# A vision tower with routed experts on one core: new slots, the last chunk by tiles, six chunks' scores centred two tiles at a time

### Which function is being tuned?

```python
h = patches(x, 8) @ W.T + b + pos_embed                  # (4, 1024, 64)
# attention over 31 neighbours at distance 2, 8 heads of 8
q, k, v = split(layernorm(h) @ w_qkv + b_qkv)
attn = softmax(einsum('blhd,blkhd->blhk', q, k[:, nbr]) * 8 ** -0.5)
h = h + einsum('blhk,blkhd->blhd', attn, v[:, nbr]) @ w_proj + b_proj
# 16 experts, the best 2 of each token
y = layernorm(h)
top, idx = top_k(softmax(y @ gate_w + gate_b), 2); top = top / top.sum()
hidden = silu(einsum('bsd,edh->bseh', y, w1)) * einsum('bsd,edh->bseh', y, w2)
h = h + einsum('bseo,bse->bso', einsum('bseh,eho->bseo', hidden, w3), one_hot(idx) * top)
```

### What was edited?

All tables of slots are new, and those that place pages, scatters and gathers, below (the tables of PE, ACT, DVE, POOL and SP have two rows, for steps below 9 and from 9 on; the row for steps below 9 is shown). The two banks `b_t` and `b_y` become neighbours, so that tiles 0 and 1, and 2 and 3, of a chunk's scores each lie in two adjoining banks; for chunks 0 to 5 one maximum and one subtraction cover two tiles. The last chunk is weighed, added and stored by tiles, with a semaphore for each tile's gathers. A wait for `ends_kept` moves from the end of `find_slots` to its users.

```diff
 PE_AT = (
-    dict(score=(2, 8, 11, 20), turn_attn=9, project=16, turn_xn1=17, turn_probs=(30, 34, 39, 41), qk=30,
-         apply_probs=(31, 43, 45, 54), v=35, turn_x2=52, logits=60, patches=53, embed=63, rank=62,
-         turn_page_ids=10),
+    dict(score=(0, 1, 8, 14), turn_attn=2, project=11, turn_xn1=13, turn_probs=(16, 22, 34, 36), qk=14,
+         apply_probs=(25, 39, 51, 56), v=21, turn_x2=44, logits=48, patches=45, embed=51, rank=60, turn_page_ids=3),
...
 ACT_AT = (
-    dict(attn=6, exp=(8, 30), xn1=17, probs=(23, 40, 43, 56), qk=26, exp_top=4, v=(53, 54), x2=58, patches=63),
+    dict(attn=0, exp=(8, 29), xn1=7, probs=(28, 30, 31, 44), qk=20, exp_top=27, v=(30, 36), x2=45, patches=51),
...
 DVE_AT = (
-    dict(centre=(7, 25, 29, 38), count_pages=4, page_ids=17, add_attention=31, stats2=34, weigh_top=34, split_x2=43,
-         divide=51, pick_top=53, place_top=53, tokens=58, stats1=61, route=53),
+    dict(centre=(5, 10, 16, 19), count_pages=7, page_ids=8, add_attention=11, stats2=17, weigh_top=63, split_x2=19,
+         divide=44, pick_top=22, place_top=42, tokens=33, stats1=56, route=62),
...
 POOL_AT = (
-    dict(normalise2=4, normalise1=52),
+    dict(normalise2=24, normalise1=56),
...
 SP_AT = (
-    dict(patches=58, keys=58),
+    dict(patches=58, keys=44),
...
-ZERO_AT = ((4, 13), (6, 13), (5, 13))
-QUAD_AT = dict(turn=0, copy=5, up=6, silu=14, gate=14, flip=24, take=29, down=33, hand=35, store=58)
+ZERO_AT = ((4, 3), (6, 8), (8, 10))
+QUAD_AT = dict(turn=1, copy=7, up=16, silu=22, gate=23, flip=35, take=36, down=42, hand=45, store=76)
...
-QUADS_FROM = ((8, 56, 14), (11, 8, 19), (14, 44, 18))
-SCATTERS_FROM = ((5, 24, 6), (7, 26, 4), (8, 55, 7), (10, 40, 19), (12, 35, 16))
-GATHERS_FROM = ((12, 4, 12), (14, 62, 6), (18, 33, 4))
-COMBINE_AFTER = 18
+QUADS_FROM = ((8, 36, 21), (11, 11, 11), (16, 63, 21))
+SCATTERS_FROM = ((5, 12, 10), (7, 25, 8), (9, 4, 7), (10, 36, 14), (14, 33, 17))
+GATHERS_FROM = ((16, 0, 1), (16, 47, 6), (19, 50, 5))
+COMBINE_AFTER = 59
+PAIR_AT = 1
...
-HI_AT = ((2, 6), (3, 2))
-LOW_AT = ((2, 23), (3, 20))
+HI_AT = ((2, 5), (2, 20))
+LOW_AT = ((2, 30), (2, 34))
...
-        b_t, b_h, b_y = bank("b_t"), bank("b_h", 2), bank("b_y")
+        b_h, b_ty = bank("b_h", 2), bank("b_ty", 2)
+        b_t, b_y = b_ty[:, 0:512], b_ty[:, 512:1024]
...
+                    for t in range(TILES):
+                        sp.wait_ge(result_made, c + 1 + t)
+                        sp.dma_start(rows[:, t], result[:, c % 2, t]).then_inc(stored[c % 2], 16)
...
-                ).then_inc(gathered[c % 3], 16)
+                ).then_inc(last_taken[t] if c == CHUNKS - 1 else gathered[c % 3], 16)
...
+            def centre_pair(c, half):
+                n = TILES * c + 2 * half
+                src = (b_h, b_ty)[half][:].rearrange("p (t s) -> p t s", t=2)[:, :, 0:H * SPAN].rearrange(
+                    "p t (h k) -> p t h k", h=H)
+                pair = slice(2 * half, 2 * half + 2)
+                dve.wait_ge(scored, n + 2)
+                nc.vector.tensor_reduce(smax[:, pair], src, AX_X, ALU.max).then_inc(maxed, 2)
+                if half == 0:
+                    wait(dve, p_turned, n)
+                dve.wait_ge(maxed, n + 2)
+                nc.vector.tensor_tensor(probs[:, pair, :, 0:SPAN], src,
+                                        smax[:, pair].unsqueeze(3).to_broadcast([128, 2, H, SPAN]),
+                                        ALU.subtract).then_inc(centred, 2)
+
             def centre(c, t):
+                if c < EARLY:
+                    if t % 2 == PAIR_AT:
+                        centre_pair(c, t // 2)
+                    return
...
             def find_slots(b):
+                wait(dve, ends_kept, b)
...
-                dve.wait_ge(ends_kept, b + 1)
...
             def count_pages(group):
                 n, runs = pages_of(group), batches_in(GROUPS[group])
+                dve.wait_ge(ends_kept, batch_of(GROUPS[group][-1]) + 1)
...
+            def combine_last(c):
+                dve.wait_ge(weighed, batch_of(c) + 1)
+                wait(dve, taken_added, c)
+                wait(dve, result_made, c)
+                wait(dve, stored[c % 2], 16 * (c // 2))
+                for t in range(TILES):
+                    at = place_of(c)[0] + t
+                    dve.wait_ge(last_taken[t], 32)
+                    nc.vector.tensor_tensor(taken_w[:, t], taken[:, c % 3, t],
+                                            top_w[:, batch_of(c), at].unsqueeze(2).to_broadcast([128, 2, E]),
+                                            ALU.mult).then_inc(weighted, 1)
+                    dve.wait_ge(weighted, c + 1 + t)
+                    nc.vector.tensor_tensor(taken_sum[:, t], taken_w[:, t, 0], taken_w[:, t, 1],
+                                            ALU.add).then_inc(taken_added, 1)
+                    dve.wait_ge(taken_added, c + 1 + t)
+                    nc.vector.tensor_tensor(result[:, c % 2, t], taken_sum[:, t], resid[:, c, t],
+                                            ALU.add).then_inc(result_made, 1)
```

More of the change, by code:

```diff
@@ L21 @@
 PE_AT = (
-    dict(score=(2, 8, 11, 20), turn_attn=9, project=16, turn_xn1=17, turn_probs=(30, 34, 39, 41), qk=30,
-         apply_probs=(31, 43, 45, 54), v=35, turn_x2=52, logits=60, patches=53, embed=63, rank=62,
-         turn_page_ids=10),
-    dict(score=(0, 5, 13, 20), turn_attn=5, project=27, turn_xn1=34, turn_probs=(24, 31, 44, 48), qk=25,
-         apply_probs=(44, 46, 48, 53), v=18, turn_x2=47, logits=53, patches=51, embed=55, rank=60,
-         turn_page_ids=25))
+    dict(score=(0, 1, 8, 14), turn_attn=2, project=11, turn_xn1=13, turn_probs=(16, 22, 34, 36), qk=14,
+         apply_probs=(25, 39, 51, 56), v=21, turn_x2=44, logits=48, patches=45, embed=51, rank=60, turn_page_ids=3),
@@ L28 @@
+    dict(score=(5, 8, 11, 16), turn_attn=3, project=17, turn_xn1=22, turn_probs=(23, 29, 34, 38), qk=20,
+         apply_probs=(31, 45, 48, 52), v=6, turn_x2=45, logits=49, patches=24, embed=0, rank=58, turn_page_ids=16))
 ACT_AT = (
-    dict(attn=6, exp=(8, 30), xn1=17, probs=(23, 40, 43, 56), qk=26, exp_top=4, v=(53, 54), x2=58, patches=63),
-    dict(attn=18, exp=(18, 29), xn1=33, probs=(46, 48, 49, 58), qk=46, exp_top=10, v=(18, 22), x2=54, patches=32))
+    dict(attn=0, exp=(8, 29), xn1=7, probs=(28, 30, 31, 44), qk=20, exp_top=27, v=(30, 36), x2=45, patches=51),
@@ L31 @@
+    dict(attn=12, exp=(17, 23), xn1=27, probs=(17, 36, 38, 45), qk=14, exp_top=2, v=(1, 19), x2=38, patches=39))
 DVE_AT = (
-    dict(centre=(7, 25, 29, 38), count_pages=4, page_ids=17, add_attention=31, stats2=34, weigh_top=34, split_x2=43,
-         divide=51, pick_top=53, place_top=53, tokens=58, stats1=61, route=53),
-    dict(centre=(8, 9, 14, 16), count_pages=11, page_ids=23, add_attention=28, stats2=31, weigh_top=48, split_x2=45,
-         divide=57, pick_top=58, place_top=60, tokens=4, stats1=18, route=62))
+    dict(centre=(5, 10, 16, 19), count_pages=7, page_ids=8, add_attention=11, stats2=17, weigh_top=63, split_x2=19,
+         divide=44, pick_top=22, place_top=42, tokens=33, stats1=56, route=62),
@@ L36 @@
+    dict(centre=(0, 9, 15, 17), count_pages=4, page_ids=17, add_attention=20, stats2=29, weigh_top=36, split_x2=45,
+         divide=58, pick_top=50, place_top=57, tokens=3, stats1=15, route=63))
 POOL_AT = (
-    dict(normalise2=4, normalise1=52),
-    dict(normalise2=37, normalise1=53))
+    dict(normalise2=24, normalise1=56),
+    dict(normalise2=36, normalise1=25))
 SP_AT = (
-    dict(patches=58, keys=58),
-    dict(patches=13, keys=36))
-ZERO_AT = ((4, 13), (6, 13), (5, 13))
-QUAD_AT = dict(turn=0, copy=5, up=6, silu=14, gate=14, flip=24, take=29, down=33, hand=35, store=58)
+    dict(patches=58, keys=44),
@@ L46 @@
+    dict(patches=63, keys=60))
+ZERO_AT = ((4, 3), (6, 8), (8, 10))
+QUAD_AT = dict(turn=1, copy=7, up=16, silu=22, gate=23, flip=35, take=36, down=42, hand=45, store=76)
 GROUPS = ((0, 1), (2, 3, 4, 5), (6, 7))
@@ L296, in vit_tower @@
         stored = [sem("stored0"), sem("stored1")]
+        last_taken = [sem(f"last_taken{t}") for t in range(TILES)]
         LNS = 3
@@ L397, in store @@
             def store(c):
-                sp.wait_ge(result_made, c + 1)
-                sp.dma_start(out[c // 2].rearrange("(t p g) e -> g p t e", t=TILES, g=2)[c % 2],
-                             result[:, c % 2]).then_inc(stored[c % 2], 16)
+                rows = out[c // 2].rearrange("(t p g) e -> g p t e", t=TILES, g=2)[c % 2]
+                if c < CHUNKS - 1:
+                    sp.wait_ge(result_made, c + 1)
+                    sp.dma_start(rows, result[:, c % 2]).then_inc(stored[c % 2], 16)
+                else:
+                    for t in range(TILES):
+                        sp.wait_ge(result_made, c + 1 + t)
+                        sp.dma_start(rows[:, t], result[:, c % 2, t]).then_inc(stored[c % 2], 16)
             sp.wait_ge(c_rows, 3)
@@ L419, in _ @@
                         store(c)
-            for g in range(2):
```

(11 more changed lines are left out.)

### What did one profiled run look like?

The page is one execution under the profiler, slowest core; times in us unless marked ns, Lnnn a source line. Parts: engine busy times, 40 slices in busy tenths (PEclk is TensorE's granted clock), DMA queues, the critical chain, the costliest instruction groups (busy, mean ns, idle before and its releaser), DMA issues.

```text
span 318.2 us, 8822 instructions
## 1 busy us (share of the span) xinstructions
PE 233.6 (73%) x3343; PEld 159.5 (50%) x3343; DVE 162.3 (51%) x580; ACT 141.8 (45%) x231; POOL 181.0 (57%) x217
## 2 busy tenths in 40 slices
PE   5959878795888938786888978768888999971000
PEld 1423535463263623443645867657777777761000
DVE  6603468755956738838287555573224243444201
ACT  1543768272271730645647737445444444540000
POOL 6302626930255873477827471557777777777760
PEclk9997999997897997999969799969999999995555
DMA  6597030363064761051213242264555537433110
GB/s 68 101 186 89 8 31 14 26 272 29 36 254 56 318 182 26 9 158 37 54 49 121 57 122 55 47 179 126 140 146 144 157 97 186 109 85 81 29 41 16
DMA packets 80109, 31.34 MB, mean 98 GB/s; under 512 B 57989, under 2 KB 76998, under 8 KB 79558
## 3 DMA queue, kind: packets, MB, share of 16 engines
q1 hardware_dynamic: 75252, 17.07, 27.6%
q0 software_dynamic: 4096, 6.30, 6.8%
q10 hardware_dynamic: 722, 7.42, 5.8%
HBM read 13.47 MB, written 16.25 MB: 93 GB/s over the span
## 4 chain that ended last, share of the span: by engine, by line
PE 35%; DVE 24%; issue 11%; ACT 9%; POOL 8%; SPq 6%; DMA 4%; POOLq 0%; DVEq 0%; ACTq 0%
POOL taken L530 5%; PE b_h L759 5%; SPq L377 5%; PE b_h L760 4%; DVE probs L1022 4%; DVE smax L1018 3%; PE b_s L779 3%; PE b_y L768 3%; DMA k_diag<-kT 3%; PE b_m L668 3%; PE b_p L656 3%; PE b_t L737 2%; ACT silu L919 2%; DVE stats L995 2%; PE b_h L639 2%
## 5 line engine op out<-in xcount | busy, mean ns | idle before, releaser
L520 POOL DMA_INDIRECT pages_x<-xn_parts,slots x64 | 63.4, 991 | 24.2 <-issue 18.1
L530 POOL DMA_INDIRECT taken<-pages_y,slots x64 | 61.6, 962 | 22.5 <-issue 21.3
L493 POOL TENSOR_TENSOR rstd<-var,neg_half 128x4 f32<-128x4 f32 x16 | 16.4, 1026 | 77.2 <-DVE var L1003 77.0
L1174 DVE TENSOR_TENSOR hidden<-silu,b_h 128x512 f32<-128x512 f32 x28 | 19.2, 686 | 48.2 <-ACT silu L919 48.1
L759 PE MATMUL b_h<-w_hi,pageT 128*128 x112 | 33.9, 329 | 5.7 <-ACT pageT L913 4.5
L760 PE MATMUL b_h<-w_lo,pageT 128*128 x112 | 30.8, 298 | 0.0
L919 ACT ACTIVATE silu<-b_h 128x512 f32<-128x512 f32 x28 | 16.7, 598 | 25.4 <-PE b_h L760 25.4
L759 PEld LDWEIGHTS b_h<-w_hi,pageT 128*128 128x128 f32 x112 | 22.4, 200 | 11.3 <-issue 10.8
L913 ACT CAST pageT<-b_t 128x512 fp32r<-128x512 f32 x28 | 16.5, 588 | 22.9 <-PE b_t L737 22.9
L858 ACT ACTIVATE probs<-probs 128x992 f32<-128x992 f32 x16 | 16.5, 1032 | 19.8 <-DVE probs L1022 19.8
L760 PEld LDWEIGHTS b_h<-w_lo,pageT 128*128 128x128 f32 x112 | 22.6, 202 | 0.2
(11 more groups left out here) (144 smaller groups left out, 474.3 us busy)
## 6 DMA issues: line engine op xcount, KB each, us to landing
page_in<-pages_x SPq DMA_DIRECT2D x28, 256.0 KB, 3.0
pages_x<-w ACTq DMA_DIRECT2D x3, 2048.0 KB, 6.6
pages_y<-page_out SPq DMA_DIRECT2D x28, 128.0 KB
w<-in_L_ffn_w_dram SPq DMA_DIRECT2D x4, 512.0 KB, 8.9
patches<-in_x_dram SPq DMA_DIRECT2D x32, 32.0 KB, 2.7
pages_x<-xn_parts,slots POOLq DMA_INDIRECT x64, 2.5
pages_x<-w ACTq DMA_DIRECT2D x1, 1024.0 KB
taken<-pages_y,slots POOLq DMA_INDIRECT x64
```

Of the source, the lines that this page charges most:

```text
L520: pool.indirect_dma_start(out=pages_x[group_of(c)], out_offset=bass.IndirectOffsetOnAxis(ap=slots[:, batch_of(c), at:at + 1], axis=0), in_ ...
L530: pool.indirect_dma_start(out=taken[:, c % 3, t, k], out_offset=None, in_=pages_y[group_of(c)][0:QUAD * PAGE * quads_of(c)], in_offset=bas ...
L1174: nc.vector.tensor_tensor(hidden[:, n % 2], silu[:, n % 2], h[:, :, 1], ALU.mult).then_inc(hid_done, 1)
```

### What were the times without the change?

| | |
|---|---|
| median of 3 executions | 319.93 us (317.94 to 320.89) |
| the profiled execution, its time | 319.97 us |
| its span | 318.2 us |
| mean granted clock of TensorE | 0.898 |
| TensorE matmul busy | 233.6 us (73%) |
| GpSimd busy | 181.0 us (57%) |
| VectorE busy | 162.3 us (51%) |
| ScalarE busy | 141.8 us (45%) |

### Did it help?

The edit cost 0.72% of the run time.

| | before | after |
|---|---|---|
| median, 20 executions each | 320.19 us | 320.57 us |
| ratio to before | | 1.0072, interval 1.0043 to 1.0102 |
| profiled execution, its span | 318.2 us | 319.1 us |
| mean granted clock of TensorE | 0.898 | 0.882 |
| VectorE busy | 162.3 us | 158.5 us |

The forecast was 312 us. The kernel became 0.7% slower by the ratio. The ratios and their intervals here leave out executions that ran slower at a lower granted clock (3 of the changed kernel's 20), the medians do not, so a ratio is not the quotient of the medians.

A forecast was written before the change was run, and what follows sets the result against it. Attention through in-order engines, TensorE busiest, was taken to bound the kernel up to about 205 us, GpSimd's indirect DMAs from 213 us. 319.9 - 3 (idle) - 1 (last combine) - 1 (pairs) - 3 (step order) = 312 us, range 302 to 322.

The forecast's parts named there:

- What bounds the kernel: Whole kernel: up to about 205 us attention through in-order engines, TensorE busiest; from 213 us to the end GpSimd's indirect DMAs.
- What it can take away is idle time: Last stage: GpSimd's 3.05 us standstill ahead of the first gather goes, with 14 of 16 scatters put first; 3 us back.
- Its length stays: Last stage, GpSimd: all 16 scatters of chunks 6 and 7 and all 64 gathers remain, so no change in length.
- frees TensorE, which is not the limit there, and so pays nothing: Middle pages: a new one every 11 slots frees TensorE, which is not the limit there; no gain.
- The first stage, 4 us: Attention of the eight chunks, up to about 205 us: 3 us from the new step order, 1 us from two-tile operations.
- the order of the eight steps: First stage: statistics and split earlier, logits ahead of the last two products; 3 us, some 0.4 us a step from TensorE's idle time.
- The start of an operation, 0.1 us: Scores of the first six chunks: two tiles at once save 24 operation starts, 0.1 us each, half on the path: 1 us.
- The tail, 1 us and the store's cost: Last combine, by tiles: three quarters go under the gathers, 1 us back; the smaller last store gains about its issues' cost.
- The rival, a wait for the second tile of each pair, 324 us: Scores: each of 12 pairs adds 0.66 us, 8 us against 4 us from the end; slower by over 1% given 0.16.

### Why was the prediction wrong?

Main cause: the new late tables, which place the pages' work, moved work of the pages from ahead of chunk 7's second normalisation to behind it, and won nothing by it. (Pages are worked on four at a time, in quads 0 to 27; 0 to 7 belong to the first group of chunks, 8 to 19 to the middle one, 20 to 27 to the last.) The normalisation came 5.0 us earlier (196.36 us against 201.40), and GpSimd's stretch from it to the end of the last gather grew by 6.1 us (113.5 against 107.4). From the end of chunk 7's attention to the end of the last gather it was 121.2 us in both kernels. The largest loss in the late stage that was taken out by itself is the order of SyncE's queue: the last group's first three loads stand behind the middle group's last stores and are issued only at 255.87 us. With only these three loads moved ahead the kernel took 316.44 us and, in a second run, 315.95, 0.989 and 0.987 of the kernel before, where the whole change stands at 1.007.

- **What bounds the kernel.** The prediction named GpSimd for the stage from 213 us on. That was right, and shown by a kernel in which the last group's loads and the stores of chunks 0 and 1 came earlier, and the latter held back the stores of pages: against the changed kernel its last gather ended 4.5 us later and its span was 4.5 us longer, while TensorE's last pages came only 0.8 us later.
- **"What it can take away is idle time", 3 us back.** This step failed, in sign. The 3.05 us ahead of the first gather were a wait for the store of quad 7, the last of the first group's pages (the program has that wait, and in all eight traces the gather starts 2.8 to 4.5 us behind the store's issue), and the new order issues that store 7.2 us later (216.59 against 209.41 us). All but two scatters of chunks 6 and 7 now precede the first gather and fill most of that time, so the wait fell to 1.66 us; but the first gather starts 7.6 us later. And three other waits came: 2.23 us for quad 15's store, 1.82 us for the weighing of chunk 0, which VectorE's new order puts behind quad 19, and 2.40 us for chunk 6's pages. Idle time beyond the usual 0.30 us rose from 3.0 to 6.9 us. I had read one wait of before, and had not looked for waits that the new order makes.
- **"Its length stays", 16 scatters and 64 gathers.** By count it did not: two scatters of chunk 5 fell behind chunk 7's normalisation too, 18 in place of 16, 2.5 us of GpSimd. They cost hardly any time, though: with the loads ahead and the old order of the attention's steps there were 16 again, and the first gather still started 24.2 us behind the normalisation, against 24.1 with 18, after 2.2 us more of idle time; the whole stretch was 110.3 us against 110.6.
- **The faster interleave "frees TensorE, which is not the limit there, and so pays nothing".** By itself right: quad 19's silu began at 248.67 us against 254.37, and nothing came of it. The step left out what happens after: TensorE stood until 259.00 us for the next pages. That hole became GpSimd's wait at 289.43 us. SyncE issued the middle group's last nine stores over 22.32 us, as their pages became ready, and right behind them the three loads, whose last scatter had been issued 13.9 us before. The Trainium skill, "DMA: Bandwidth & Descriptors", section "Anatomy of one DMA — SWDGE (gpsimd) path", says that DMA engines do not wait on semaphores and that any such wait happens on the issuing sequencer. The section is about DMAs issued by GpSimd; for those of SyncE the traces here agree, as the loads went out at 243.65 us once they were placed ahead of the last three stores.
- **The first stage, 4 us (3 from the order of the eight steps, 1 from the pairs).** The number, 5.0 us at chunk 7's normalisation, came near by luck; the source was wrong. The attention of chunk 7 ended at 188.62 us against 187.54, later than before. The 5 us arose behind it, in steps 9 and 10 of the pipeline, where one quad stands in the way and not three: from the attention's end to the normalisation it was 7.7 us against 13.9. With the late tables alone put back it was 13.9 us again and the normalisation at 201.03 us; with the loads ahead and the old order of the first eight steps it was 7.7 and 195.26 us. The pairs alone gave a ratio of 1.0001 (0.9958 to 1.0044).
- **The start of an operation, 0.1 us.** Measured, one operation over two tiles in place of two saves 2 x 0.664 - 1.187 = 0.14 us for the maximum and 2 x 0.675 - 1.193 = 0.16 us for the subtraction. On the path it was worth nothing that can be measured. The Trainium skill, "VectorE: DVE Perf Modes", section "The TRN2 errata — SBUF-src ops pay a fixed extra latency per instruction", measures a fixed term of about 150 cycles on a copy, which at its 0.96 GHz would be 0.16 us, an estimate from that page; its table has 120 cycles for a source in PSUM, 0.125 us by the same estimate. The scores are in PSUM here, and both measured savings lie above 0.125 us, the subtraction's at 0.16.
- **The tail, 1 us and the store's cost.** VectorE's last operations moved 0.8 us nearer to the last gather (2.3 us from its end to theirs, against 3.1). From those operations' end to the end of the span, where the store runs, it was 7.0 against 6.3 us, so from the end of the last gather to the end of the span 9.3 against 9.4: behind the four small stores most of it was lost again.
- **The rival, a wait for the second tile of each pair, 324 us.** Not seen: the pairs alone gave 1.0001 of the kernel before.

What stays open: of the 4.1 to 6.6 us that the three loads are worth by the timings, 2.9 are traced to GpSimd's stretch. The waits for quad 15's store and for the weighing of chunk 0 were not taken out one by one. Why the changed kernel with old late tables is 1.4% slower than before (0.6 to 2.2%) was not tried further; its trace has GpSimd's stretch 2.0 us longer, with two more scatters in it, which are at most 2.5 us.

### What carries over to other kernels?

Where every engine works in program order, a change of the order is to be checked on the queue that only issues transfers, too: list, for each group of work, which loads stand behind which stores, and ask whether a load could start while the last results are still being made. On a stage bound by one engine, add up that engine's idle time over the whole stage before and after, not one wait; time won ahead of the stage is kept only if each of its inputs comes earlier by as much. A number that comes out as forecast is still to be traced to its place: here 5 us were where they were expected, came from another part of the change, and were only moved from one stretch to the next, which a sum over both stretches shows (121.2 us in both kernels).

### What did the runs show of the hardware?

TensorE's granted clock fell with its holes. In the changed kernel it was 0.75 on average from 246 to 262 us, where TensorE was busy for 8.56 of 16 us, against 1.00 before, with 15.04 of 16 us; the two windows, after and then before:

```profile
246.00:262.00 16.00, 8.56 (x55) 7.16 (x55) 5.84 (x12) 2.94 (x5) 10.82 (x13) 0.75 0.54 127
```

```profile
246.00:262.00 16.00, 15.04 (x109) 12.47 (x108) 5.58 (x11) 7.71 (x14) 11.77 (x14) 1.00 0.51 131
```

In stretches of 2 us the clock was 1.00 (2.4 GHz) up to 252 us and 0.99 from 252 to 254, then 0.50 (1.2 GHz) from 254 to 264 us, and 0.95 and 1.00 in the two stretches behind. TensorE had been busy for 1.13 us of each of the two stretches before it fell, and for 1.88 us of the one before it rose. Its first matmuls behind the hole ran at the lower level, one of them, and one of the same kind at 1.00 earlier on:

```profile
261.54 0.41 PE L765 MATMUL b_h<-w_hi,pageT 128*128 x1
```

```profile
212.34 0.28 PE L765 MATMUL b_h<-w_hi,pageT 128*128 x1
```

So the hole cost more than its own length. In the changed kernel quad 20's silu came 14.4 us after quad 19's, where the kernel with the loads ahead needed 9.1 and the one before 3.6; how much of that is the clock and how much the wait was not measured apart.
